# Expert gather ahead of the up projection, with a third buffer for the expert activations

### What is the reference?

```python
q = einsum('btd,ed->bte', x, W_q)              # 4 heads, two halves each
sim = einsum('pbthn,hkpn->pbthk', q, keys)
scores, indices = ...                          # top 8 of 8 x 8 sums of the two halves' top 8
de, ue = down_embed[indices], up_embed[indices]
w = silu(einsum('btd,bthkd->bthk', x, de) * softmax(scores))
experts = einsum('bthk,bthkd->btd', w, ue)
dense = einsum('bti,di->btd', silu(einsum('btd,id->bti', x, W_up)), W_down)
out = layernorm(x + dense + experts)
```

### Which lines change?

The loop that makes the up projection (icg) is moved as a whole behind the loop that makes gall (ec). `argc` and `wsil` get a third buffer, which the expert chain takes in turn (`it % 3`); GpSimd's `p1` stays at two. The first half of the down projection names only `pbig` and no longer `pbig0` and `pbig1`.

```diff
-        argc = [fsb("argc%d" % i, [128, 1024], BF16) for i in range(2)]
-        wsil = [fsb("wsil%d" % i, [128, 1024], BF16) for i in range(2)]
+        argc = [fsb("argc%d" % i, [128, 1024], BF16) for i in range(3)]
+        wsil = [fsb("wsil%d" % i, [128, 1024], BF16) for i in range(3)]
...
-                for icg in range(8):
-                    db = "wstr%d" % (icg % 2)
...
-                        P.op("scalar", f, reads=[pb, "big32"], writes=[pb, "big32"])
-
                 for ec in range(8):
                     wb = "wstr%d" % (ec % 2)
...
+                for icg in range(8):
+                    db = "wstr%d" % (icg % 2)
...
+                        P.op("scalar", f, reads=[pb, "big32"], writes=[pb, "big32"])
+
                 dn1 = [(pqs, "pqs"), (pg[0], "pg0"), (pg[1], "pg1")]
...
-                        wl = ["pbig", "pbig0", "pbig1"] if dcg == 0 else [n for _, n in dn1]
+                        wl = ["pbig"] if dcg == 0 else [n for _, n in dn1]
...
                             pp = it % 2
+                            pa = it % 3
...
-                            def f(v, t4=t4, ecc=ecc, pp=pp):
+                            def f(v, t4=t4, ecc=ecc, pp=pa):
                                 return v.tensor_tensor(argc[pp][:], q2[:],
...
-                                        "argc%d" % pp],
-                                 writes=["argc%d" % pp])
+                                        "argc%d" % pa],
+                                 writes=["argc%d" % pa])
...
-                                P.op("scalar", f, reads=["argc%d" % pp, "rdt%d" % t4, "wsil%d" % pp],
-                                     writes=["wsil%d" % pp])
+                                P.op("scalar", f, reads=["argc%d" % pa, "rdt%d" % t4, "wsil%d" % pa],
+                                     writes=["wsil%d" % pa])
```

More of the change, by code:

```diff
@@ L764, in build_nc, with f @@
                           (pbig[:, 0:512], "pbig0"), (pbig[:, 512:1024], "pbig1")]
+                for ec in range(8):
+                    wb = "wstr%d" % (ec % 2)
+                    off = (ec % 2) * KC * 512
+                    def f(sy, ec=ec, off=off):
+                        dst = wstr[:, off:off + KC * 512]
+                        return sy.dma_start(dst.rearrange("p (k c) -> p k c", k=KC),
+                                            kview(det_b[:, ec * 512:(ec + 1) * 512]))
+                    P.op("sync", f, reads=["det_b", wb], writes=[wb], dma=True, stream=wb)
+                    for t4 in range(4):
+                        bank, pb = gbanks[(ec * 4 + t4) % 4]
+                        def f(t, ec=ec, t4=t4, off=off, bank=bank):
+                            r = None
+                            for kc in range(KC):
+                                r = t.matmul(bank,
+                                             x1b[:, xo + kc * CH + t4 * 128: xo + kc * CH + (t4 + 1) * 128],
+                                             wstr[:, off + kc * 512: off + (kc + 1) * 512],
+                                             start=(kc == 0), stop=(kc == KC - 1))
+                            return r
+                        P.op("tensor", f, reads=[wb, xr], writes=[pb])
+                        def f(sc, ec=ec, t4=t4, bank=bank):
+                            return sc.activation(gall[:, t4 * E + ec * 512: t4 * E + (ec + 1) * 512],
+                                                 bank, AF.Copy)
+                        P.op("scalar", f, reads=[pb, "gall%d_%d" % (t4, ec)],
+                             writes=[pb, "gall%d_%d" % (t4, ec)])
                 for icg in range(8):
@@ L793, in build_nc @@
                         P.op("scalar", f, reads=[pb, "big32"], writes=[pb, "big32"])
[L795 to L820, removed]
                 dn1 = [(pqs, "pqs"), (pg[0], "pg0"), (pg[1], "pg1")]
@@ L888, in build_nc, with f, mk_add @@
                                  reads=["q2", "gall%d_%d" % (t4, 2 * ecc), "gall%d_%d" % (t4, 2 * ecc + 1),
-                                        "argc%d" % pp],
-                                 writes=["argc%d" % pp])
+                                        "argc%d" % pa],
+                                 writes=["argc%d" % pa])
                             sres = "ss%d_%d" % (t4, ecc)
                             if h == 0:
-                                def f(sc, t4=t4, ecc=ecc, pp=pp):
+                                def f(sc, t4=t4, ecc=ecc, pp=pa):
                                     return sc.activation(ssum[:, t4 * E + ecc * 1024: t4 * E + (ecc + 1) * 1024],
                                                          argc[pp][:], AF.Silu, scale=rdt[:, t4 * 4: t4 * 4 + 1])
-                                P.op("scalar", f, reads=["argc%d" % pp, "rdt%d" % t4, sres], writes=[sres])
+                                P.op("scalar", f, reads=["argc%d" % pa, "rdt%d" % t4, sres], writes=[sres])
                             else:
-                                def f(sc, t4=t4, h=h, pp=pp):
+                                def f(sc, t4=t4, h=h, pp=pa):
                                     return sc.activation(wsil[pp][:], argc[pp][:], AF.Silu,
                                                          scale=rdt[:, t4 * 4 + h: t4 * 4 + h + 1])
-                                P.op("scalar", f, reads=["argc%d" % pp, "rdt%d" % t4, "wsil%d" % pp],
-                                     writes=["wsil%d" % pp])
-                                def mk_add(t4=t4, ecc=ecc, pp=pp, sres=sres):
+                                P.op("scalar", f, reads=["argc%d" % pa, "rdt%d" % t4, "wsil%d" % pa],
+                                     writes=["wsil%d" % pa])
+                                def mk_add(t4=t4, ecc=ecc, pp=pa, sres=sres):
                                     def f(g):
```

### What did one profiled run look like?

One profiled execution on the slowest core, in us unless ns is written; L12 is line 12 of the kernel. 1 busy time (PEld: TensorE's weight loads), 2 busy tenths in 40 slices (PEclk: granted clock), 3 DMA queues, 4 the chain that ended last, 5 costly groups with the idle time before them and its releaser, 6 DMA issues.

```text
span 3306.2 us, 21431 instructions; the slowest of 8 cores (3273.7 to 3306.2 us)
## 1 busy us (share of the span) xinstructions
PE 1429.5 (43%) x6192; PEld 596.6 (18%) x6192; DVE 1242.7 (38%) x1765; ACT 719.2 (22%) x915; POOL 588.6 (18%) x269
## 2 busy tenths in 40 slices
PE   1947546200039600472980027299101746930064
PEld 0412112000014200121430013043000313410031
DVE  1544443220000676304047740504676031276602
ACT  2221221100013222211332221133222112322220
POOL 0000000000000445100035520002553000155400
PEclk9978677555569855685995568699555878975577
DMA  8101100399975300031440003044100214420012
GB/s 205 52 0 39 37 1 13 60 111 110 110 118 153 109 0 0 26 83 51 153 133 14 0 13 91 32 152 138 35 0 0 71 41 137 137 74 0 0 42 80
DMA packets 181427, 216.54 MB, mean 65 GB/s; under 512 B 24512, under 2 KB 164928, under 8 KB 180288
## 3 DMA queue, kind: packets, MB, share of 16 engines
q1 hardware_dynamic: 176816, 176.21, 18.1%
q0 software_dynamic: 4496, 38.96, 10.3%
HBM read 241.52 MB, written 46.14 MB: 87 GB/s over the span
## 4 chain that ended last, share of the span: by engine, by line
PE 34%; DVE 32%; ACT 13%; another core or an unknown queue 8%; DMA 7%; issue 4%; DVEq 1%; ACTq 0%; SPq 0%; POOLq 0%
DVE q L878 11%; DVE argc L884 8%; PE pbig L957 7%; ACT wsil L900 7%; DVE ssum L907 5%; PE pg L784 3%; PE pg L810 3%; PE pbig L810 3%; PE pbig L784 3%; ACT big L980 2%; DMA out<-otmp 2%; PE pbu L408 2%; PE py L435 2%; PE py L439 2%
## 5 line engine op out<-in xcount | busy, mean ns | idle before, releaser
L868 POOL TENSOR_TENSOR p<-expuv 128x1024 f32<-128x1024 bf16 x256 | 582.2, 2274 | 1916.2 <-DVE q L878 1421.8
L884 DVE TENSOR_TENSOR argc<-q,gall 128x1024 bf16<-128x1024 bf16 x256 | 252.3, 985 | 764.3 <-ACT gall L817 605.3
L933 PE MATMUL pbig<-big,ustr 128*128 128x512 bf16 x128 | 37.0, 460 | 885.9 <-DVE zf L916 885.9
L878 DVE SCALAR_TENSOR_TENSOR q<-p,thr 128x1024 bf16<-128x1024 f32 x256 | 361.8, 1413 | 45.0 <-DVE ssum L907 32.9
L900 ACT ACTIVATE wsil<-argc,rdt 128x1024 bf16<-128x1024 bf16 x192 | 220.3, 1147 | 641.7 <-DVE argc L884 641.7
L957 PE MATMUL pbig<-big,uestr 128*128 128x512 bf16 x1024 | 263.4, 419 | 45.1 <-ACT big L980 22.9
L784 PE MATMUL pg<-x1b,wstr 128*128 128x512 bf16 x512 | 124.1, 398 | 365.5 <-DMA wstr<-wupt_b 365.4
L907 DVE TENSOR_TENSOR ssum<-ssum,wsil 128x1024 bf16<-128x1024 bf16 x192 | 176.2, 918 | 259.7 <-ACT wsil L900 259.7
L933 PEld LDWEIGHTS pbig<-big,ustr 128*128 128x128 bf16 x128 | 14.3, 114 | 908.6 <-issue 899.5
L957 PEld LDWEIGHTS pbig<-big,uestr 128*128 128x128 bf16 x1024 | 102.8, 105 | 201.9 <-issue 127.6
L784 PEld LDWEIGHTS pg<-x1b,wstr 128*128 128x128 bf16 x512 | 51.4, 102 | 437.3 <-issue 383.6
(11 more groups left out here) (125 smaller groups left out, 1741.1 us busy)
## 6 DMA issues: line engine op xcount, KB each, us to landing
wstr<-wupt_b SPq DMA_DIRECT2D x32, 1024.0 KB, 6.0
wstr<-det_b SPq DMA_DIRECT2D x32, 1024.0 KB, 5.6
ustr<-wdnt_b SPq DMA_DIRECT2D x64, 512.0 KB, 3.9
uestr<-uem_b SPq DMA_DIRECT2D x256, 128.0 KB, 2.2
ufc_s<-u_pre SPq DMA_DIRECT2D x4, 2048.0 KB, 11.0
ufc_s<-u_own SPq DMA_DIRECT2D x4, 2048.0 KB, 12.1
det_b<-det POOLq DMA_DIRECT2D x1, 8192.0 KB, 90.9
wupt_b<-wupt POOLq DMA_DIRECT2D x1, 8192.0 KB, 167.1
```

The source lines that it names most:

```text
L868: return e.tensor_tensor(p1[pp][:].rearrange("p (a b) -> p a b", a=16), xb_[:, :, None].to_broadcast([128, 16, 64]), yb_[:, None, :].to_br ...
L878: return v.scalar_tensor_tensor(q2[:], p1[pp][:], thr4[:, t4 * 4 + h: t4 * 4 + h + 1], p1[pp][:], ALU.is_ge, ALU.mult)
L884: return v.tensor_tensor(argc[pp][:], q2[:], gall[:, t4 * E + ecc * 1024: t4 * E + (ecc + 1) * 1024], ALU.mult)
```

### What were the times without the change?

| what | value |
|---|---|
| time, median of 2 runs | 3301.31 us (3297.03 to 3305.59) |
| profiled execution: time, span | 3307.9 us, 3306.2 us |
| spans of the 8 cores | 3273.7 to 3306.2 us |
| TensorE matmul busy | 1429.5 us (43%) |
| VectorE busy | 1242.7 us (38%) |
| ScalarE busy | 719.2 us (22%) |
| GpSimd busy | 588.6 us (18%) |
| chain that ended last | TensorE 34%, VectorE 32%, ScalarE 13% |
| conversions, issue to landing: det, wupt, wdnt, uem | 90.9, 167.1, 245.3, 323.2 us |
| stage 1: up, gall, and from there to the next products (core 5) | 1555 to 1619, 1619 to 1681, 1681 to 1955 us |

### What happened to the run time?

Run time went down by 0.52%.

The changed kernel takes 3287.3 us (median of 29 runs, 3276.51 to 3359.15) against 3306.58 us of the kernel before in the same comparison (28 runs). The ratio is 0.9948, 95% interval 0.9931 to 0.9966: 17 us less, between 11 and 23. The profiled execution took 3291.34 us, with spans of 3257.5 to 3289.8 us over the cores and a mean granted clock of 0.720 to 0.723 (0.718 to 0.722 in the kernel before).

A forecast was written before the change was run, and what follows sets the result against it. Each of the four stages was taken as bound by VectorE's expert chain (q, argc, sum: 64 iterations) where the change acts. From 3301 us, the third buffer's 16 us gave 3285 us, range 3265 to 3302.

The forecast's parts named there:

- the earlier gather gains nothing: VectorE's first wait shortens by the up projection's 62 us in each stage, but turns into a buffer wait about 62 us longer.
- The rival that would have been much faster: ScalarE's expert SiLUs pass the up SiLUs: 4 x 62 us, about 3053 us; given little, faster by over 2% 0.05.
- The rival on the slower side: SiLU table load (1.3 us) and last up SiLU directly ahead of expert SiLUs; 4 us lost each stage, 3317 us; slower 0.03.
- The term for the third buffer: VectorE finishes one more iteration before its buffer wait: 4.04 us in each of four stages, 16 us in all.
- buffers don't help there: Later iterations of the expert chain gain nothing from buffers, as VectorE's own stream orders add, q, argc.
- The 0 to 2 us of stage 0: Gain from the weight load's earlier place in the queue in stage 0, where it waits out the background conversions.

The follow-up runs named there:

- run 58: Not a run label: in "TensorE's up products of stage 1 run 58 us", "run" is a verb and 58 us the duration, from 1561.01 to 1619.10.

### Why was the prediction right, and the term that was mis-sized?

**The main cause.** A third argc buffer (argc is VectorE's product of the masked weights, q, with gall, which ScalarE's SiLU then reads) lets VectorE run one more iteration ahead of ScalarE in each of four stages. From ScalarE's first expert SiLU to the last down product the four stages together took 1120.4 us before, 1099.5 with the change and 1099.4 with the argc buffer alone, 21 us less. With that buffer alone, in the old order, the kernel took 3277.93 us, 0.9945 (0.9913 to 0.9977) of the kernel before, and the whole change took 0.9931 (0.9902 to 0.9961) in the same comparison. With the new order alone it took 3305.84 us, 1.001 (0.9985 to 1.0035).

**That the earlier gather gains nothing was right.** The prediction said that the expert SiLUs stand behind both the gall copies and the up SiLUs in ScalarE's stream, so that the sum of both phases decides, in whichever order. The traces show it: with the new order alone VectorE's wait for gall fell from 605.3 to 373.3 us and its wait for a buffer rose from 129.8 to 351.0. That is 58 and 55 us a stage, not the 62 of the prediction: TensorE's up products of stage 1 run 58 us, from 1561.01 to 1619.10, the gall products 56, and the windows of 64 and 62 us in the table of the page before (1555 to 1619 and 1619 to 1681) are 6 us longer than these. In the changed kernel ScalarE reached its first expert SiLU 113.7 to 114.1 us after TensorE's first product of the two phases, against 113.9 to 115.1 before.

**The rival that would have been much faster was priced nearly right, in part by luck.** It was said that if expert SiLUs could pass the up SiLUs the kernel would take about 3053 us, and that program order forbids it. With the up products and their SiLUs listed between the first 32 iterations, the kernel took 3066.53 us. The price was four times 62 us; the interleaving brought 52 a stage (54 less 2.1 that the chain got longer), 207 us in all, and the buffer, which the price left out, another 21.

**The rival on the slower side did not come about.** The table load and the last up SiLU ahead of the expert SiLUs should have cost up to 4 us a stage. The table is loaded at the first up SiLU, as in the kernel before, 54 us ahead of the expert SiLUs in stage 1 (1612.20 and 1666.49), and the stretch to the first expert SiLU is not longer in any stage by more than 0.1 us.

**The term for the third buffer was too small: 21 us instead of 16.** One iteration saved at the head of the chain, 4.04 us, came out exactly (first sum 11.37 us after ScalarE's first expert SiLU before, 7.33 us after). The step that failed is "buffers don't help there", said of the later iterations: they brought another 1.2 us a stage. The sum came within 2 us of the result partly by luck: it started from 3301 us, the median of two runs, where the kernel before took 3306.58 beside the changed one, and these 5 us hide the 5 that were missing. In stage 1 the stretch from first expert SiLU to last down product fell from 280.03 to 274.75 us, 5.28; from the fifth argc to the last it is 266.22 us before (1683.19 to 1949.41) and 264.98 after (1670.06 to 1935.04), 1.24. The two make up the 5.28. The last argc, before and after:

```profile
1949.41 0.69 DVE L884 TENSOR_TENSOR argc<-q,gall 128x1024 bf16<-128x1024 bf16 x1
```

```profile
1935.04 0.69 DVE L885 TENSOR_TENSOR argc<-q,gall 128x1024 bf16<-128x1024 bf16 x1
```

The 1.24 us lie where a later block of head 0 begins (iterations 16, 32 and 48 of the 64, counted from 0), whose iterations have no sum to pace VectorE: the three pieces from argc 15 to 21, 31 to 37 and 47 to 53 of stage 1 took 78.3 us together with two buffers, 77.1 with three and 75.5 with four. The timeline of the kernel before there, in stage 1 (GpSimd's next p, VectorE's argc of iteration 18):

```profile
1743.80 2.66 DVE L878 SCALAR_TENSOR_TENSOR q<-p,thr 128x1024 bf16<-128x1024 f32 x1 [0.17 <-DVE argc L884]
1746.61 1.90 POOL L868 TENSOR_TENSOR p<-expuv 128x1024 f32<-128x1024 bf16 x1 [1.23 <-DVE q L878]
1746.64 2.42 DVE L884 TENSOR_TENSOR argc<-q,gall 128x1024 bf16<-128x1024 bf16 x1 [0.17 <-DVE q L878]
```

The same place in the changed kernel:

```profile
1730.67 2.66 DVE L879 SCALAR_TENSOR_TENSOR q<-p,thr 128x1024 bf16<-128x1024 f32 x1 [0.17 <-DVE argc L885]
1733.44 0.69 DVE L885 TENSOR_TENSOR argc<-q,gall 128x1024 bf16<-128x1024 bf16 x1
1733.48 2.40 POOL L869 TENSOR_TENSOR p<-expuv 128x1024 f32<-128x1024 bf16 x1 [1.23 <-DVE q L879]
1734.30 2.66 DVE L879 SCALAR_TENSOR_TENSOR q<-p,thr 128x1024 bf16<-128x1024 f32 x1 [0.17 <-DVE argc L885]
```

Both engines are released by the end of the same q. GpSimd starts 0.15 us after it in both. With two buffers argc starts 0.18 us after it, behind GpSimd, and takes 2.42 us; with three it starts 0.11 us after it, ahead, and takes 0.69, while GpSimd takes 2.40 instead of 1.90 and the next q 2.66 instead of 1.28. In these rows the one that starts second is held up until the first is done. With two buffers the program lists a wait for ScalarE at the argc of iterations 18, 19 and 20 of such a block, with three at 19 and 20, with four at 20 alone, because the sums of the block before already cover the older SiLUs; and in stage 1 the argc that take 2.4 us there are 18, 19 and 20 with two buffers, 19 and 20 with three, 20 alone with four; the next two blocks go alike, and in the other stages one or two argc depart from this. That the listed wait makes the 0.07 us is read from this agreement; no run took the wait out by itself. The Trainium skill, in "SBUF — State Buffer", section "Who interferes with whom", says that a VectorE instruction with two SBUF inputs contends with a GpSimd instruction that reads SBUF, that the ports they share are locked exclusively, and that the order of issue decides who blocks. The rows agree: argc and q have two SBUF inputs, and 2.42 us is what is left of GpSimd's 1.90 us plus argc's own 0.69, within 0.2 us.

The totals of the two profiles (us busy and mean ns, then the idle time before) show the exchange: argc got cheaper by 27 us, q dearer by 16.5.

```profile
L884 DVE TENSOR_TENSOR argc<-q,gall 128x1024 bf16<-128x1024 bf16 x256 | 252.3, 985 | 764.3 <-ACT gall L817 605.3
...
L878 DVE SCALAR_TENSOR_TENSOR q<-p,thr 128x1024 bf16<-128x1024 f32 x256 | 361.8, 1413 | 45.0 <-DVE ssum L907 32.9
```

```profile
L885 DVE TENSOR_TENSOR argc<-q,gall 128x1024 bf16<-128x1024 bf16 x256 | 225.1, 879 | 746.8 <-ACT gall L787 425.1
...
L879 DVE SCALAR_TENSOR_TENSOR q<-p,thr 128x1024 bf16<-128x1024 f32 x256 | 378.3, 1478 | 46.0 <-DVE ssum L908 33.9
```

**The 0 to 2 us of stage 0 stay open.** From the first query product to the first product of the two phases stage 0 took 310.2 us before and 308.9 after, but 306.6 in another execution of the changed kernel, 303.9 with the order alone and 306.6 with the buffers alone; the executions differ by more than the term. What the prediction took for granted there is shown: the first two weight loads, now issued when det has landed and not wupt, took 230.4 and 232.6 us to land instead of 160.2 and 162.5, and TensorE waited 276.0 us for them instead of 281.1.

### What carries over to other kernels?

Before moving a producer earlier, follow each engine's own stream to the first instruction that consumes the result and one step on, to the one that frees the buffer behind it: here 56 us of lead a stage stopped after three iterations, at a SiLU that ScalarE's program order kept behind the other phase. Listing the up SiLUs between the expert SiLUs took 7.1% off; moving TensorE's phase took nothing. When a change mixes a reorder and a buffer, run each alone: the ratio of the mixture could have been credited to the reorder.

### What had not been expected of the hardware

A difference of 0.07 us in VectorE's start set whether it or GpSimd went first, and with that which of them was held up: an argc started 0.11 us behind its q took 0.69 us, one started 0.18 us behind it, after GpSimd, took 2.42 us. During the conversions in HBM a megabyte of weights took 160 to 233 us to land, against a median of 5.4 us over the changed kernel's loads; between 802 and 881 us of the kernel before, the queue of the loads (q1) moved 256 packets (0.26 MB) and that of the conversions (q0) 274 (8.45 MB), about one for one, and in the next 69 us 225 and 224. The Trainium skill, in "DMA: Bandwidth & Descriptors", section "Queues, rings and completion order", says that each DMA engine takes turns between its queues packet by packet; the counts agree. So the load moved 1 KB for each 31 KB of the conversions, which fits its slowness; no run changed the size of the packets.

```profile
q0 software_dynamic: 274, 8.45, 96.9%
q1 hardware_dynamic: 256, 0.26, 2.6%
```
